# Expert matmuls as four 128x32 column tiles instead of one on the whole array

**Profiler page.** One profiled execution on the slowest core, in us unless ns is written; L12 is line 12 of the kernel. 1 busy time (PEld: TensorE's weight loads), 2 busy tenths in 40 slices (PEclk: granted clock), 3 DMA queues, 4 the chain that ended last, 5 costly groups with the idle time before them and its releaser, 6 DMA issues.

```text
span 4058.1 us, 177687 instructions; the slowest of 8 cores (4034.4 to 4058.1 us)
## 1 busy us (share of the span) xinstructions
PE 3711.8 (91%) x80652; PEld 2732.5 (67%) x80652; DVE 2308.8 (57%) x10035; ACT 1055.8 (26%) x4746; POOL 537.5 (13%) x743
## 2 busy tenths in 40 slices
PE   3566667999999999999999999999999999999988
PEld 2344445667777777777777777777777777777777
DVE  2346564565656655675657656665556656566332
ACT  1122222222222222232222322223222322222120
POOL 0000000211012110211102110121102110121131
PEclk9899999999999999999999999999999999999999
DMA  7433344633323332333323332233323333233566
GB/s 124 87 72 80 65 75 106 172 110 124 117 106 112 128 126 107 112 129 115 117 106 116 132 118 106 106 121 128 117 106 112 121 123 112 106 115 134 190 249 227
DMA packets 53348, 489.92 MB, mean 121 GB/s; under 512 B 5744, under 2 KB 22384, under 8 KB 26480
## 3 DMA queue, kind: packets, MB, share of 16 engines
q1 hardware_dynamic: 36928, 411.41, 27.6%
q0 software_dynamic: 15664, 67.14, 9.2%
HBM read 528.90 MB, written 58.72 MB: 145 GB/s over the span
## 4 chain that ended last, share of the span: by engine, by line
PE 90%; DVE 5%; ACT 2%; issue 2%; DMA 1%; POOL 0%; DVEq 0%; POOLq 0%
PE z L301 51%; PE pp L179 24%; PE pp L197 12%; DVE zt L567 3%; ACT hist L376 2%; PE xps L154 1%; DMA gwT<-gwT 1%; PE mps L249 0%; PE mps L220 0%; PE mps L270 0%; DVE z L557 0%; DVE rs_sb L463 0%; DVE rtR L511 0%; DVE rtR L508 0%; ACT wbc L358 0%
## 5 line engine op out<-in xcount | busy, mean ns | idle before, releaser
L301 PE MATMUL z<-whT,hist 128*32 128x256 f16 x65504 | 2190.9, 275 | 263.8 <-ACT hist L376 220.8
L301 PEld LDWEIGHTS z<-whT,hist 128*32 128x32 f16 x65504 | 1566.4, 97 | 771.9 <-ACT hist L376 656.4
L567 DVE STREAM_TRANSPOSE zt<-z 128x128 f32<-128x128 f32 x2048 | 648.8, 317 | 1502.2 <-PE z L301 1498.6
L376 ACT ACTIVATE hist<-zt 128x4 f16<-128x4 f32 x2048 | 452.5, 221 | 2779.2 <-DVE zt L567 2779.2
L179 PE MATMUL pp<-u,wsl 128*128 128x256 f16 x8192 | 1100.5, 275 | 3.0 <-issue 3.0
L179 PEld LDWEIGHTS pp<-u,wsl 128*128 128x128 f16 x8192 | 708.8, 98 | 307.7 <-issue 239.1
L557 DVE STREAM_SHUFFLE z<-xi 128x256 f32<-128x256 f32 x2048 | 865.4, 423 | 0.0
L620 POOL TENSOR_TENSOR s1w<-s,wbc 128x256 f32<-128x256 f32 x512 | 358.6, 700 | 1944.8 <-ACT s L338 1944.8
L568 DVE STREAM_TRANSPOSE zt<-z 128x128 f32<-128x128 f32 x2048 | 560.9, 274 | 0.0
L197 PE MATMUL pp<-act,wsl 128*128 128x256 f16 x4096 | 538.0, 274 | 0.0
L379 ACT ACTIVATE hist<-zt 128x4 f16<-128x4 f32 x2048 | 453.0, 221 | 0.0
(11 more groups left out here) (84 smaller groups left out, 710.7 us busy)
## 6 DMA issues: line engine op xcount, KB each, us to landing
wsl<-w SPq DMA_DIRECT2D x192, 2048.0 KB, 8.6
w<-moe_w POOLq DMA_DIRECT2D x24, 2048.0 KB, 14.4
ru<-x_fm POOLq DMA_DIRECT2D x16, 512.0 KB, 5.8
outT<-ru SPq DMA_DIRECT2D x8, 1024.0 KB, 11.3
x<-x_fm POOLq DMA_DIRECT2D x8, 512.0 KB, 7.0
wiT<-wiT POOLq DMA_DIRECT2D x1, 2048.0 KB, 24.2
whT<-whT POOLq DMA_DIRECT2D x1, 2048.0 KB, 35.2
bi_bc<-b_in SPq DMA_DIRECT2D x4, 32.0 KB, 7.2
```

What stands on the lines that cost most here:

```text
L301: mi = te.matmul(out=zp[t % 3][32 * g:32 * g + 32, 0:256], lhsT=h_chunk(t, b), rhs=whT16[:, b * D + 256 * g: b * D + 256 * (g + 1)], start ...
L376: sc.activation(out=bass.AP(hist, t % HR, [[KC * HR, 128], [HR, 4]]), in_=bass.AP(zt[0], 0, [[128, 128], [32, 4]]), func=AF.Tanh)._wait_ge ...
L567: v.transpose(out=zt[0][:, :], in_=zp[t % 3][:, 0:128])._wait_ge(s_z, t + 1).then_inc(s_ta, 1)
```

**Starting point.**

| What | Value |
|---|---|
| median of 3 runs | 4063.14 us |
| profiled execution: its own time | 4059.61 us |
| profiled execution: span of the slowest core | 4058.1 us |
| spans of the 8 cores | 4034.4 to 4058.1 us |
| TensorE matmul busy | 3711.8 us (91%), 80,652 instructions |
| TensorE weight load busy | 2732.5 us (67%) |
| VectorE / ScalarE / GpSimd busy | 57% / 26% / 13% |
| recurrence matmuls (L301) busy | 2190.9 us |
| gate and up (L179) / down (L197) busy | 1100.5 us / 538.0 us |
| chain that ended last | TensorE 90%, VectorE 5%, ScalarE 2% |

**Computes.**

```python
xi = jnp.einsum('btd,hd->bth', x, Wi) + bi
def step(h, xt):
    h_new = jnp.tanh(xt + h @ Wh.T + bh)
    return (h_new, h_new)
...
g = jnp.einsum('th,eih->tei', x, gate_proj)       # 16 experts, H = 1024, I = 512
u = jnp.einsum('th,eih->tei', x, up_proj)
act = jax.nn.silu(g) * u
expert_out = jnp.einsum('tei,ehi->teh', act, down_proj)
y = jnp.einsum('teh,te->th', expert_out, combine)  # routing weights, top 4 of 16
...
x = _layernorm(x + recurrence(x))
x = _layernorm(x + experts(x))
```

**Modification.** Each expert matmul on the whole array, gate, up and down alike, is given as four on 128x32 column tiles. Tile `g` takes 32 columns of the weights as stationary operand, the same 256 moving columns, and writes 32 partitions of the same PSUM tile. The wait stays on the first of the four, and the semaphore's increment on the last. A group of four counts as one unit of the fill, so the order of the work is the same.

```diff
-                                    mi = te.matmul(out=pp[q % 3][:, NT * half:NT * (half + 1)],
-                                                   lhsT=wsl[n % NS][:, 4096 * half + II * kc + 128 * ic:
-                                                                    4096 * half + II * kc + 128 * (ic + 1)],
-                                                   rhs=u16[k % 2][:, NT * kc:NT * (kc + 1)],
-                                                   start=(kc == 0), stop=(kc == KC - 1), skip_group_check=True)
-                                    if half == 0 and kc == 0:
...
+                                    w0 = 4096 * half + II * kc + 128 * ic
+                                    for g in range(4):
+                                        mi = te.matmul(out=pp[q % 3][32 * g:32 * (g + 1), NT * half:NT * (half + 1)],
+                                                       lhsT=wsl[n % NS][:, w0 + 32 * g:w0 + 32 * (g + 1)],
+                                                       rhs=u16[k % 2][:, NT * kc:NT * (kc + 1)],
+                                                       start=(kc == 0), stop=(kc == KC - 1),
+                                                       tile_position=(0, 32 * g), skip_group_check=True)
+                                        if half == 0 and kc == 0 and g == 0:
...
-                                mi = te.matmul(out=pp[(h + 1) % 3][:, 0:NT], lhsT=wsl[n % NS][:, 128 * i:128 * (i + 1)],
-                                               rhs=act16[:, NT * i:NT * (i + 1)],
-                                               start=(i == 0), stop=(i == 63), skip_group_check=True)
...
+                                for g in range(4):
+                                    mi = te.matmul(out=pp[(h + 1) % 3][32 * g:32 * (g + 1), 0:NT],
+                                                   lhsT=wsl[n % NS][:, 128 * i + 32 * g:128 * i + 32 * (g + 1)],
+                                                   rhs=act16[:, NT * i:NT * (i + 1)],
+                                                   start=(i == 0), stop=(i == 63),
+                                                   tile_position=(0, 32 * g), skip_group_check=True)
```

More of the change, by code:

```diff
@@ L178, in moe @@
                                             te.wait_ge(s_wl[n % NS], 16 * (n // NS + 1))
-                                    mi = te.matmul(out=pp[q % 3][:, NT * half:NT * (half + 1)],
-                                                   lhsT=wsl[n % NS][:, 4096 * half + II * kc + 128 * ic:
-                                                                    4096 * half + II * kc + 128 * (ic + 1)],
-                                                   rhs=u16[k % 2][:, NT * kc:NT * (kc + 1)],
-                                                   start=(kc == 0), stop=(kc == KC - 1), skip_group_check=True)
-                                    if half == 0 and kc == 0:
[L185 to L188, removed]
+                                    w0 = 4096 * half + II * kc + 128 * ic
[6 more added lines that the diff above has]
+                                        if half == 0 and kc == 0 and g == 0:
+                                            if q >= 3:
+                                                mi._wait_ge(s_act, 64 * k + q - 2)
+                                            elif k > 0:
+                                                mi._wait_ge(s_y, 8 * (k - 1) + 6 + q)
                             mi.then_inc(s_gu, 1)
@@ L196, in moe @@
                                     te.wait_ge(s_wl[n % NS], 16 * (n // NS + 1))
-                                mi = te.matmul(out=pp[(h + 1) % 3][:, 0:NT], lhsT=wsl[n % NS][:, 128 * i:128 * (i + 1)],
-                                               rhs=act16[:, NT * i:NT * (i + 1)],
-                                               start=(i == 0), stop=(i == 63), skip_group_check=True)
[L200 to L205, removed]
+                                for g in range(4):
[4 more added lines that the diff above has]
+                                                   tile_position=(0, 32 * g), skip_group_check=True)
+                                    if h == 0 and i == 0 and g == 0:
+                                        mi._wait_ge(s_act, 64 * k + 62)
+                                    elif h == 0 and i >= 62 and g == 0:
+                                        mi._wait_ge(s_act, 64 * k + i + 1)
+                                    elif h >= 3 and i == 0 and g == 0:
+                                        mi._wait_ge(s_y, 8 * k + h - 2)
                             mi.then_inc(s_dn, 1)
```

**Predicted.** TensorE was taken to bound the steps with expert work, down to a 1.733 us chain floor. Saving 0.08 us on about 1700 steps, some 140 us, with the 250 us tail unchanged, gave 3920 us, range 3880 to 3990 us.

**After the run.** The edit cost 12.7% of the run time.

The changed kernel takes 4590.19 us, the median of 6 runs, against 4075.78 us for the kernel before in the same comparison; the ratio is 1.1272, with a 95% interval of 1.1244 to 1.1300. The profiled execution took 4580.23 us with a span of 4578.6 us.

What follows compares the result with a forecast made beforehand.

Steps and rivals of the forecast that it cites:

- TensorE bounds the stretch: Recurrence steps once expert work has begun: the next step's first matmul starts almost as soon as the expert matmuls are issued.
- each change between tiles and whole array costs 0.1 us: Between recurrence tiles and whole-array expert matmuls: about 0.1 us a change, 0.2 us a step, removed from most steps.
- Four tiles take as long as one matmul: Expert work: four tiles span 0.11 us at the recurrence's pace, so TensorE takes 1.57 us per step.
- a floor of 1.733 us: Step time of early steps with TensorE idle, set by the chain from the last tile through transpose and tanh.
- A mean of 1.745 us: Mean recurrence step after the change, against 1.824 us before; includes steps that keep the array changes.
- a saving of 0.08 us a step, 140 us in all: Recurrence with expert work: 0.08 us saved on each of about 1700 steps, some 140 us.
- one step of twelve: Steps with the small normalization and routing matmuls, about one in twelve, which were to keep the array changes.
- The tail stays at 250 us: Whole-array matmuls after the recurrence: 250 us, unchanged if four tiles match one matmul.

**Why the prediction was wrong.**

The forecast was 3920 us, the outcome 4590 us, slower instead of faster. **The main cause is the supply of instructions to TensorE.** Four column tiles for each expert matmul raise the matmuls from 80,652 to 117,516, each with its weight load. TensorE's instructions come by DMA in blocks of 256, and a block now lasts about 4 us instead of about 6 us; the next one is fetched only when TensorE has begun the last one it has. While a 2 MB weight load of 7.1 us runs, the next block is held: it mostly starts to move 4 to 6 us after the load began, takes 1 us, and TensorE goes on about 1.4 us after that. TensorE stood still 322 times for over 0.3 us, each time at the end of a block, 490 us in all, against 24 times and 42 us before. With the weight loads cut to 64 KB and every instruction kept, 34 stops (53 us) were left and the kernel took 4008.81 us; with the same number of instructions but no column tiles in the expert work (each whole-array matmul split into four of 64 columns) it took 4613.81 us with 292 stops. So the number of instructions together with the weight traffic makes the loss. Neither does alone: the many instructions without the traffic took 4008.81 us, and the traffic costs the kernel before next to nothing (4059.61 us with it, 4055.53 us with the small loads).

How a step came out at 2.054 us instead of the forecast 1.745 us (1000 to 3700 us): with loads cut to 64 KB it is 1.770 us. 218 of 1314 steps hold a stop of over 0.15 us and take 3.30 us, 1.49 us more than the other 1096 at 1.807 us, which is 218 x 1.49 / 1314 = 0.247 us on the mean. The 0.037 us between 1.807 and 1.770 us are steps at a low clock: 47 of these steps, with a mean granted clock below 0.99, take 2.58 us, the others 1.774 us. In the trace, 32 recurrence tiles after a stop of 2.57 us span 1.71 us instead of 0.88 us.

Point by point:

- *TensorE bounds the stretch, and each change between tiles and whole array costs 0.1 us.* Borne out as far as the rows go: in steps without a stop the 32 recurrence tiles span 0.88 us and are followed at once by the expert tiles, against 0.99 us with whole-array matmuls behind them.
- *Four tiles take as long as one matmul, and the chain through transpose and tanh sets a floor of 1.733 us.* Right for undisturbed steps: the median plain step (no small matmuls, no input projection) is 1.733 us in the changed kernel, 1.748 us before.
- *A mean of 1.745 us, a saving of 0.08 us a step, 140 us in all.* The saving is too large. With loads cut to 64 KB in both kernels it is 1.814 - 1.770 = 0.044 us a step, and 47 us in all, one execution each. The median plain step before was already only 0.015 us above the floor, so there was little to gain in it: plain steps came down from 1.777 to 1.742 us on average. Steps with small normalization and routing matmuls, 6% of all, stayed at 1.97 us, 0.23 us over the floor; for the mean that is little more than the 0.14 us in one step of twelve that I had allowed. Steps with input projection (23%), at 1.78 us, were left out of the sum.
- *The tail stays at 250 us.* Wrong: 351 us. It has 35 stops (55 us), and TensorE is busy for 265 us of it instead of 224 us, at a mean granted clock of 0.84 in place of 0.95. That four tiles nearly match one matmul held: with the loads cut to 64 KB the tail took 266 to 269 us on six of the eight cores.

**What to carry to other kernels.**

Before splitting matmuls into more and smaller ones, count TensorE's instructions (matmuls and weight loads), work out how long a block of 256 lasts at the new pace, and compare it with the longest load that shares the DMA engines plus the 2.4 us that a block took here from its start to the first matmul. A block that lasts less is a warning and not yet a loss: the kernel before, at 5.8 us against 7.1 + 2.4 us, stopped for only 4 us between 1000 and 3700 us, the changed kernel, at 3.9 us, for 295 us. A change that leaves the array as busy as before can still lose 13% in this way. Equal "issue" waits at distances of 128 matmuls, or whole multiples, are the mark of it in a trace.

**What the runs showed of the hardware.**

- In the dense tail the granted clock fell to 0.81, between its levels of 0.5 (1.2 GHz) and 1.0 (2.4 GHz), on all 8 cores of the changed kernel, for 145 to 156 us of it on each (on two of them also near 800 us). The kernel before shows no 0.81 on any core in its profiled execution, though TensorE is busy for 224 of the 253 us of its tail. With the loads cut to 64 KB two cores of one die showed it in the tail (0.81 from 3850 to 3950 us on core 4) and the other six did not (1.00 on core 0); with whole-array matmuls of 64 columns, or loads in quarters, no core did. What sets it off is open.
- A whole-array matmul with only 64 moving columns comes about every 34 ns between recurrence steps (24 in 0.81 us, the change of array included), in the dense tail every 29 ns (277 in 8.24 us, with the last one's own time). Its 128-column weight load did not hold it to more.
- A load of 512 KB takes 2.95 us by 32 partitions and 2.8 us by 2048 columns, where 2 MB take 7.1 us: four small loads one by one hold the queue for over half as long again as one large one. Given at once, four by partitions take 10.9 us and four by columns 8.5 us.
- The queue that brings TensorE's instructions runs about one block of 256 ahead: with the loads cut to 64 KB the packet of a block starts 0.1 to 1.25 us after TensorE has begun the block before it.
